# Hidden layer's output product as two fp16 halves, statistics over half the columns, and an earlier first copy

## The edit

In the second stage w_out is kept as fp16. A bound on |z| is worked out once from the scale of the weights and the largest bias; ScalarE multiplies the transposed hidden values with its inverse (times 16384) as it copies them, and the residual addition multiplies back. GpSimd splits each copied block of 512 into an fp16 high half and an fp16 rest; TensorE multiplies both with the fp16 weights. GpSimd's residual work is cut in two, with the four splits between the parts. The statistics of z cover the first two of four blocks, and the aggregate comes behind the second. In the first stage ScalarE's first context copies come ahead of the first root, and VectorE's ahead of the statistics of x.

```diff
@@ phase_a, scalar
             act.wait_ge(const, 4)
+            evict_context(0, 0, 0)
             ln_root(1)
-            evict_context(0, 0, 0)
@@ phase_a, vector
+            for c in (1, 3):
+                evict_one(0, 0, 0, c, 1)
             norm_stats(1, *range(GB))
             norm_moments(1, 1)
             norm_inverse(1)
             norm_apply(*range(GB))
-            for c in (1, 3):
-                evict_one(0, 0, 0, c, 1)
@@ phase_b, gpsimd
+            def split_hidden(t, n):
+                at = slice(n * 4, (n + 1) * 4)
+                if n == 0 and not (isinstance(t, int) and t == 0):
+                    pool.wait_ge(o_full, t)
+                hold(pool, hT_set, t * ZB + (n + 3), passed)
+                nc.gpsimd.tensor_copy(h_hi[:, at, :], hT[:, at, :]).then_inc(hhi_set, 1)
+                pool.wait_ge(hhi_set, t * ZB + (n + 1))
+                nc.gpsimd.tensor_tensor(h_lo[:, at, :], hT[:, at, :], h_hi[:, at, :], ALU.subtract).then_inc(hlo_set, 1)
+
             def tile(t, k, prev, prev2, more_z, more_ln):
                 if prev2:
-                    finish(t - 2)
+                    finish_first(t - 2)
+                if prev:
+                    for n in range(ZB):
+                        split_hidden(t - 1, n)
+                if prev2:
+                    finish_rest(t - 2)
 
             tiles(pool, tile)
-            finish(TILES - 2)
-            finish(TILES - 1)
+            finish_first(TILES - 2)
+            for n in range(ZB):
+                split_hidden(TILES - 1, n)
+            finish_rest(TILES - 2)
+            finish_first(TILES - 1)
+            finish_rest(TILES - 1)
@@ phase_b, scalar
             def evict_hidden(t, n):
                 act.wait_ge(hT_full, t * ZB + (n + 1))
-                nc.scalar.copy(hT[:, n * 4:(n + 1) * 4, :], tb[n % 2][:].rearrange("p (c q) -> p c q", c=4)).then_inc(hT_set, 1)
+                act.wait_ge(hlo_set, t * ZB + (n + 1))
+                nc.scalar.activation(hT[:, n * 4:(n + 1) * 4, :], tb[n % 2][:].rearrange("p (c q) -> p c q", c=4), ACT.Identity,
+                                     scale=h_up[:, 0:1]).then_inc(hT_set, 1)
@@ phase_b, vector
                 dve.wait_ge(z_full, t * ZB + (n + 1))
                 nc.vector.scalar_tensor_tensor(z[k][:, n * 512:(n + 1) * 512], zb[n][:], z_scale[:], syn_b[:, n * 512:(n + 1) * 512],
                                                ALU.mult, ALU.add).then_inc(z_free, 1)
+                if n >= ZSTAT:
+                    return
                 dve.wait_ge(z_free, t * ZB + (n + 1))
                 nc.vector.bn_stats(zstats[:, n, :], z[k][:, n * 512:(n + 1) * 512]).then_inc(zst_set, 1)
-                if n == ZB - 1:
-                    hold(dve, zst_set, t * ZB + ZB, passed)
+                if n == ZSTAT - 1:
+                    hold(dve, zst_set, t * ZSTAT + ZSTAT, passed)
                     nc.vector.bn_aggr(zmv[:], zstats[:]).then_inc(zmv_set, 1)
...
-                nc.vector.scalar_tensor_tensor(y[:], ob[:], scale[:, 1:2], xr[:], ALU.mult, ALU.add).then_inc(ob_free, 1)
+                nc.vector.scalar_tensor_tensor(y[:], ob[:], h_down[:], xr[:], ALU.mult, ALU.add).then_inc(ob_free, 1)
...
+            nc.vector.tensor_reduce(syn_top[:], syn_b[:], AX.X, ALU.max, apply_absolute_value=True).then_inc(thr_set, 1)
+            dve.wait_ge(thr_set, WINDOW + 6)
+            nc.vector.tensor_scalar(top_t[:], scale[:, 0:1], float(D), syn_top[:], ALU.mult, ALU.add).then_inc(thr_set, 1)
+            dve.wait_ge(thr_set, WINDOW + 7)
+            nc.vector.tensor_scalar(top_t[:], top_t[:], 1e-20, 1.0 / TOP, ALU.max, ALU.mult).then_inc(thr_set, 1)
+            dve.wait_ge(thr_set, WINDOW + 8)
+            nc.vector.reciprocal(h_up[:], top_t[:]).then_inc(scale_set, 1)
+            nc.vector.tensor_scalar(h_down[:], top_t[:], scale[:, 1:2], None, ALU.mult).then_inc(scale_set, 1)
@@ phase_b, tensor
                 for n in range(ZB):
-                    pe.wait_ge(hT_set, t * ZB + n + 3)
+                    pe.wait_ge(hlo_set, t * ZB + (n + 5))
                     for c in range(4):
                         m = n * 4 + c
-                        mm = nc.tensor.matmul(ob[:], hT[:, m, :], w_out[:, m, :], start=m == 0, stop=m == NC_ - 1)
+                        for half in (h_hi, h_lo):
+                            mm = nc.tensor.matmul(ob[:], half[:, m, :], w_out[:, m, :], start=m == 0 and half is h_hi,
+                                                  stop=m == NC_ - 1 and half is h_lo)
                 mm.then_inc(o_full, 1)
 
             def count_bad(t):
                 pe.wait_ge(bad_set, 2 * t + 2)
+                pe.wait_ge(hT_set, t * ZB + 2)
```

More of the change, by code:

```diff
@@ L946, in phase_b @@
     UP = 1024.0
+    TOP = 16384.0
     ZB = N // 512
+    ZSTAT = ZB // 2
     WCH = 4
@@ L957, in phase_b @@
         neg, tern = sb("neg", [P, NC_ * D], BF16), sb("tern", [P, NC_ * D], BF16)
-        w_syn, w_out = sb("w_syn", [P, DC, N], F16), sb("w_out", [P, NC_, D])
+        w_syn, w_out = sb("w_syn", [P, DC, N], F16), sb("w_out", [P, NC_, D], F16)
         syn_b, out_b, gam, bet = sb("syn_b", [P, N]), sb("out_b", [P, D]), sb("gam", [P, D]), sb("bet", [P, D])
@@ L964, in phase_b @@
         z_scale = sb("z_scale", [P, 1])
+        syn_top, top_t, h_up, h_down = sb("syn_top", [P, 1]), sb("top_t", [P, 1]), sb("h_up", [P, 1]), sb("h_down", [P, 1])
         x_in, xn = sb("x_in", [P, D]), sb("xn", [P, D])
@@ L971, in phase_b @@
         z = [w_raw[:, k * N:(k + 1) * N] for k in range(2)]
-        zstats, zmv, zsd = sb("zstats", [P, ZB, 6]), sb("zmv", [P, 2]), sb("zsd", [P, 1])
+        zstats, zmv, zsd = sb("zstats", [P, ZSTAT, 6]), sb("zmv", [P, 2]), sb("zsd", [P, 1])
         step_w, nt, sgn = sb("step_w", [P, 1]), sb("nt", [P, 1]), sb("sgn", [P, N], BF16)
@@ L981, in phase_b @@
         h, hT = sb("h", [P, N]), sb("hT", [P, NC_, P])
+        h_hi, h_lo = sb("h_hi", [P, NC_, P], F16), sb("h_lo", [P, NC_, P], F16)
         x_res, xr, xb2 = sb("x_res", [P, D]), sb("xr", [P, D]), sb("xb2", [P, D])
@@ L992, in phase_b @@
         x_ld, r_ld, y_st = sem("x_ld"), sem("r_ld"), sem("y_st")
-        passed, passed_sp = sem("passed"), sem("passed_sp")
+        passed = sem("passed")
         ln_a, mv_set, std_set, xn_set, xT_full, hi_set, lo_set = (sem(n) for n in (
@@ L998, in phase_b @@
             "t_set", "e_set", "nv_set", "v_set", "u_a", "thr_a", "bad_set", "bad_full", "flag_set"))
-        hid_set, h_set, hT_full, hT_set, o_full, ob_free = (sem(n) for n in ("hid_set", "h_set", "hT_full", "hT_set", "o_full", "ob_free"))
+        hid_set, h_set, hT_full, hT_set, hhi_set, hlo_set, o_full, ob_free = (sem(n) for n in (
+            "hid_set", "h_set", "hT_full", "hT_set", "hhi_set", "hlo_set", "o_full", "ob_free"))
         xr_a, xr_set, xres_set, y_a, ymv_set, ystd_set, yn_set, yo_a, yo_set = (sem(n) for n in (
@@ L1038, in finish @@
             def finish(t, last):
-                hold(sp, yo_set, t + 2, passed_sp)
+                hold(sp, yo_set, t + 2, passed)
                 sp.dma_start(one(x2_t, t), yo[:]).then_inc(y_st, 16)
@@ L1046, in tile @@
                 if more_ln:
-                    hold(sp, xn_set, t + 2, passed_sp)
+                    hold(sp, xn_set, t + 2, passed)
                     sp.dma_start(x_in[:], one(x1_t, t + 2)).then_inc(x_ld, 16)
@@ L1069, in _, with finish_first @@
             pool.sem_inc(yo_set, 1)
-            def finish(t):
+            pool.sem_inc(hlo_set, 4)
+            def finish_first(t):
                 link = linked(pool, xr_a, 2 * t)
@@ L1077, in finish, with finish_rest @@
                 nc.gpsimd.tensor_tensor(xr[:], xr[:], out_b[:], ALU.add).then_inc(xr_set, 1)
+            def finish_rest(t):
                 pool.wait_ge(yn_set, t + 1)
+                link = linked(pool, xr_a, 2 * t + 1)
                 link(nc.gpsimd.tensor_tensor(xr[:], yn[:], gam[:], ALU.mult))
@@ L1150, in _ @@
             evict_weights(1)
+            act.wait_ge(scale_set, 6)
             z_root(0)
@@ L1351, in _ @@
             dve.wait_ge(thr_set, WINDOW + 5)
+            dve.wait_ge(v_ld, 64)
+            nc.vector.tensor_reduce(syn_top[:], syn_b[:], AX.X, ALU.max, apply_absolute_value=True).then_inc(thr_set, 1)
[6 more added lines that the diff above has]
+            nc.vector.tensor_scalar(h_down[:], top_t[:], scale[:, 1:2], None, ALU.mult).then_inc(scale_set, 1)
             dve.wait_ge(v_ld, 64)
@@ L1475, in tile @@
                     hidden_in(t + 1, 0)
+                if more_z:
                     hidden_in(t + 1, 1)
```

## What the kernel has to compute

```python
scale = jnp.mean(jnp.abs(W))                                  # ternary_quant
q = jnp.clip(jnp.round(W / (scale + 1e-08)), -1.0, 1.0) * scale
...
z = x_flat @ ternary_quant(W_syn).T + b_syn                   # 3200 x 2048
topv, _ = jax.lax.top_k(z, k)                                 # k = 204
thresh = topv[:, -1:]
hidden = jnp.where(z >= thresh, jax.nn.relu(z), 0.0)
out = hidden @ ternary_quant(W_out).T + b_out
return layernorm(x + out, gamma, beta)
```

## The kernel as it stood

| what | value |
|---|---|
| median of three runs | 4353.4 us (4352.63 to 4355.46) |
| profiled execution, its own time | 4353.57 us |
| its span | 4351.8 us |
| busy over the span | PE 94%, DVE 58%, ACT 43%, POOL 7% |
| busy in 100 us of the second stage (2700 to 2800 us) | PE 92.53, DVE 82.60, ACT 69.06, POOL 20.36 us |
| granted TensorE clock there | 1.00 |
| cut to hidden values, same place in two neighbouring tiles | starts 2698.02 and 2723.17 us |
| last output product | starts 3010.13 us, 14.68 us |
| last residual addition after it | starts 3024.84 us |

### One profiled run, no edit

One profiled execution on the slowest core, in us unless ns is written; L12 is line 12 of the kernel. 1 busy time (PEld: TensorE's weight loads), 2 busy tenths in 40 slices (PEclk: granted clock), 3 DMA queues, 4 the chain that ended last, 5 costly groups with the idle time before them and its releaser, 6 DMA issues. The chain is left out here.

```text
span 4351.8 us, 62583 instructions
## 1 busy us (share of the span) xinstructions
PE 4085.3 (94%) x19148; PEld 2238.1 (51%) x19148; DVE 2515.8 (58%) x6162; ACT 1878.9 (43%) x4055; POOL 312.9 (7%) x225
## 2 busy tenths in 40 slices
PE   7999999999999999999994999996699999999998
PEld 3555555555555555555552444443455555555554
DVE  3644635536356264462635788885566666666665
ACT  2423424324244242432424666764354555554554
POOL 0000000000000000000001112112300000000000
PEclk9999999999999999999996999998899999999998
DMA  5103121031120311313003000001301111101110
GB/s 150 50 30 91 42 81 55 31 104 36 64 79 21 106 44 37 85 43 90 32 6 114 25 29 32 33 29 62 123 28 34 36 34 36 34 28 35 36 34 10
DMA packets 150608, 224.98 MB, mean 52 GB/s; under 512 B 8522, under 2 KB 77770, under 8 KB 149761
## 3 DMA queue, kind: packets, MB, share of 16 engines
q1 hardware_dynamic: 150401, 222.43, 16.7%
HBM read 178.96 MB, written 43.45 MB: 51 GB/s over the span
## 5 line engine op out<-in xcount | busy, mean ns | idle before, releaser
L1459 PE MATMUL b_o<-b_w_out,b_hT 128*128 128x512 f32 x800 | 350.6, 596 | 20.6 <-DVE b_y L1331 20.6
L796 PE MATMUL a_pj<-a_xT,a_wqo 128*128 128x400 f32 x1024 | 360.9, 505 | 6.5 <-issue 5.8
L832 PE MATMUL a_pj<-a_wv,a_cT 128*121 128x512 f32 x768 | 360.8, 592 | 0.0
L832 PE MATMUL a_pj<-a_wk,a_cT 128*121 128x512 f32 x768 | 354.3, 596 | 0.9 <-DVE a_cT L517 0.9
L2145 PE MATMUL c_pj<-c_wvT,c_cT 128*121 128x512 f32 x768 | 352.2, 595 | 0.0
L900 PE MATMUL a_pj<-a_qo,a_wqo 128*128 128x400 f32 x1024 | 350.0, 500 | 0.7 <-DVE a_qo L601 0.7
L2142 PE MATMUL c_pj<-c_cT,c_wkT 128*128 128x361 f32 x1024 | 344.0, 474 | 0.0
L1137 ACT ACTIVATE b_sgn<-b_w_raw,b_nt 128x2048 bf16<-128x2048 f32 x150 | 299.9, 1999 | 51.7 <-DVE b_nt L1264 34.4
L356 ACT ACTIVATE a_qo<-a_pj,a_bqw,a_qw 128x400 f32<-128x400 f32 x128 | 87.6, 685 | 501.4 <-PE a_pj L796 501.4
L1783 ACT ACTIVATE c_p<-c_p,c_low 100x361 f32<-100x361 f32 x512 | 301.6, 592 | 5.7 <-DVE c_low L2023 5.3
L342 ACT COPY a_pT<-a_tb 121x384 f32<-121x384 f32 x256 | 122.5, 479 | 412.9 <-PE a_tb L876 411.4
(11 more groups left out here) (260 smaller groups left out, 6310.7 us busy)
## 6 DMA issues: line engine op xcount, KB each, us to landing
a_wqo<-in_L_xattn_Wq_dram SPq DMA_DIRECT2D x32, 1024.0 KB, 5.1
a_wqo<-in_L_xattn_Wo_dram SPq DMA_DIRECT2D x32, 1024.0 KB, 5.3
ctxT<-a_cT SPq DMA_DIRECT2D x32, 726.0 KB, 3.9
c_cT<-ctxT SPq DMA_DIRECT2D x32, 726.0 KB, 4.8
a_c_in<-in_ctx_dram SPq DMA_DIRECT2D x32, 484.0 KB
c_f_in<-in_L_ffn_factors_dram SPq DMA_DIRECT2D x8, 1024.0 KB, 5.6
a_c_in<-in_ctx_dram SPq DMA_DIRECT2D x32, 238.0 KB
a_x_in<-in_x_dram SPq DMA_DIRECT2D x8, 800.0 KB
```

Source lines behind the costliest of these rows:

```text
L796: last = nc.tensor.matmul(pj_bank(part, u)[:, 0:GT], wq_set(h // 4)[:, c, h % 4 * HD:(h % 4 + 1) * HD], xT[:, c, :], start=c == 0, stop=c ...
L832: last = nc.tensor.matmul(out, cT[:, jn % 2, c, e * EW:(e + 1) * EW], w[:, c, :], start=c == 0, stop=c == DC - 1)
L1459: mm = nc.tensor.matmul(ob[:], hT[:, m, :], w_out[:, m, :], start=m == 0, stop=m == NC_ - 1)
```

## A guess before measuring

The prediction took a VectorE and ScalarE chain to bound the second stage. Its terms, -6.5 - 5 + 5 + 1.6 + 3, came to about -2 us: 4351 us, range 4328 to 4378 us.

## Timing with the edit

Slower: a run takes 0.55% more time than it did.

The kernel after takes 4376.09 us in the median (4374.11 to 4377.57, four runs), against 4353.39 us before: the ratio is 1.0055, with a 95% interval of 1.0043 to 1.0067. It is slower by 22.7 us. The profiled execution's span is 4372.9 us, against 4351.8 us.

What follows compares the result with a forecast made beforehand.

Steps and rivals of the forecast that it cites:

- 5 us won and 5 us lost: Second stage, 25 tiles: about 5 us gained at 0.2 us a tile, and 5 us charged for contention with GpSimd.
- VectorE and ScalarE set the pace: Second stage: a chain of VectorE and ScalarE, not TensorE at 92.5% busy, sets the 25.1 us between tiles.
- the product would shrink: Second stage's output product: falls from 14.0 us to at most 8.7 us a tile.
- The step that failed: Second stage, TensorE: the 5 us a tile saved on the output product lie off the chain and become idle time.
- The charge for contention with GpSimd: Second stage: one more VectorE normalisation, late in the tile, falls under GpSimd's new work, charged 0.2 us a tile.
- GpSimd's added work: Second stage: four copies and four subtractions give GpSimd about 10 us more a tile.
- The saving from the shorter statistics: Second stage: two z statistics of 0.69 us leave the chain; 0.2 us a tile expected, about 5 us over 25 tiles.
- The early first copies: First stage: first key product starts near 23 us instead of 29.61, held by weight transfers instead; saves 6.5 us.
- The preparation of the bound: Before the second stage's first tile: the bound on the hidden values costs some 1.6 us net.
- The tail: End of the second stage: the last residual waits behind the split, about 3 us lost.
- The way to slower that the prediction named: Second stage: two VectorE normalisations wait 0.8 us longer for GpSimd in each tile, 40 us, 4391 us; slower had chance 0.28.

## Afterwards

### Why the prediction was wrong

The main cause of the slowdown is that the shorter output product left TensorE idle at a place where its next work is needed at once, and that the new splits on GpSimd hold up VectorE; both lengthen the tile of the second stage, from 25.20 to 26.36 us, 27.9 us in all. With TensorE kept busy by repeated products the kernel fell from 4376.1 to 4361.5 us; with the blocked VectorE steps written in a form that reads one tensor it fell to 4361.3 us; with both to 4354.3 us, which can't be told from the 4352.1 us of the kernel before, though its second stage is still 5.0 us longer.

The forecast was a gain of about 2 us, and the kernel lost 22.7 us. That 4376.1 us still lies between the stated 4328 and 4378 us is luck: in the tiles of the second stage 5 us won and 5 us lost were to cancel, and 27.9 us were lost.

That VectorE and ScalarE set the pace, and not TensorE with its 92.5% of busy time, was right: with half of the output product's time gone the stage became no faster, not even with the clock at 1.00 (25.61 us a tile). That the product would shrink was right as well, to about 7 us from 14.0 where at most 8.7 were said.

The step that failed is the next one: that these microseconds, off the chain, simply become idle time. In a tile read from the trace TensorE then waited 6.67 us for VectorE's row test, and the stretch that followed was granted 0.50 of the clock, 1.2 GHz in place of 2.4. The third z block took 3.4 us in place of 1.74, the transposes of the hidden values came late, and ScalarE's next search started 9.3 us after the cut in place of 7.3. So work that stood off the chain came onto it. With the wait filled the clock was 1.00 throughout, and the search started at 7.3 us again. The Trainium skill ("TensorE: Matmul & The Clock Gate", "Part 1: The HAM clock gate") says that the slow clock is the default and activity releases it; the trace agrees, by the 0.50 behind the wait.

The charge for contention with GpSimd was mis-sized and put on the wrong operations. One more normalisation was expected to be held up, for 0.2 us a tile; the norm of y stayed at 0.55 us. Held up was the step of the search ahead of the residual addition: one such step stood 0.92 us, to the end of a split's subtraction, and took 0.22 us alone. The first guess of a tile grew too, from 0.15 to 0.88 us, but it waits for a residual addition that GpSimd made before the change as well, and cost nothing: from the norm of y to the next cut a middle tile takes 9.10 us against 9.09. What the two have in common is two tensor inputs in SBUF. Rewritten with one tensor and per-partition scalars they took 0.27 and 0.20 us, the first of them beside the same splits, and 14.8 us of the kernel's time came back. The Trainium skill ("SBUF — State Buffer", "Who interferes with whom") says that a VectorE instruction with two SBUF inputs contends with a GpSimd instruction that reads SBUF; this case agrees, down to instructions of one element a partition. Two tensors are not the only case: the normalisation ahead of z reads one, and it took 1.33 us beside a GpSimd addition and 0.55 us alone, before the change and after. GpSimd's added work, estimated as 10 us, was 4 x (0.61 + 1.16) = 7.1 us.

The saving from the shorter statistics, put at 0.2 us a tile, is nothing: with all four blocks restored the kernel took 4376.2 us. VectorE gets to the wide product sooner but waits there for GpSimd's last residual addition, which hangs on the norm of y; the distance from that norm is 3.18 us with either set of statistics.

The early first copies won 5.9 us up to the first query product, where 6.5 were said, with the first key product at 24.32 us, where about 23 was said. But the query products behind it lost 1.7 us again, with a granted clock of 0.53 in their first 3 us where it was 1.00 before, and 4.1 us were kept. The preparation of the bound, charged with 1.6 us, cost nothing net: from the start of the second stage to the first cut both kernels take 99.71 us. The tail, charged with 3 us, was 0.2 us shorter. The last residual addition does wait behind the splits and what follows them on GpSimd, but a split took 1.8 us, less than assumed: the addition starts 25.90 us after the last cut, and started 26.09 us after it when it waited for the output product.

The way to slower that the prediction named, VectorE's normalisations waiting longer for GpSimd, was not the one that came: they kept their times.

### What to carry to other kernels

Before shortening work on an engine that isn't the limit, look at what that engine does next: if it will then wait, and its next work feeds the limiting chain, a lower clock behind the wait can cost time on a chain that the shortened work never touched. When work moves to GpSimd, list the VectorE instructions on the chain that will run beside it, small ones too, those that read two tensors from SBUF first, and rewrite what can take its second operand as a per-partition scalar. Then see in the trace whether a longer instruction lengthened the stretch that it stands in: the first guess here grew from 0.15 to 0.88 us and cost nothing. A saving in front of an instruction that already ends its wait on another engine is none.

### What the runs showed of the hardware

A TensorE that worked 24 matmuls more in a tile made the kernel 14.6 us faster. A step of one element a partition, 0.22 us alone, took up to 1.20 us on VectorE beside GpSimd's splits. GpSimd cast 128 x 512 fp32 values to fp16 in 0.6 to 0.8 us, and subtracted an fp16 from an fp32 tensor of that size in 1.16 us, less than the 1.27 us of an addition in fp32.

What is left open: with both repairs a middle tile still takes 25.76 us against 25.46. It is not the wide product, though that took 2.89 us in place of 2.34 beside GpSimd: it starts sooner, and from the norm of y to the next cut the tile takes 8.98 us against 9.09. The rest lies ahead of the norm. There a step of the search that still reads two tensors took 0.31 us in the median in place of 0.16, and ScalarE's copies of the hidden values, which now scale them, 0.69 us in place of 0.59; neither was taken away by itself.
